# TensorE's three batch loops written out for four batches

## The chip, the cores and the metric

The kernel runs on one core of one Trainium2 chip. A core has five engines with an instruction stream each: TensorE (PE, matmuls; its weight loads are listed as PEld), VectorE (DVE), ScalarE (ACT), GpSimd (POOL), and SyncE (SP), which issues all DMAs here. They meet only at semaphores. The metric is the device time of one execution in microseconds, lower is better.

## The reference

Four residual layers work on an image tensor x of 4 batches, 48 channels and 256 x 256 pixels in float32. Each normalises its input by groups first.

```
# layer 0: channel attention
x = x + L0(gn(x))   # 1x1 conv to q,k,v; 3x3 depthwise; 48x48 attention over channels; 1x1 conv
# layers 1 and 2: recurrences over rows (down, up) and over columns (right, left)
x = x + L1(gn(x))   # each step: next = row + conv1d(previous, 5 taps) + bias
x = x + L2(gn(x))
# layer 3: gated feed-forward with a filter on 8x8 patches
h = depthwise3x3(einsum('bchw,oc->bohw', x, w_in));  x1, x2 = split(h)
y = einsum('bchw,oc->bohw', gelu(x1) * x2, w_out)
x = x + irfft2(rfft2(patches(y)) * fft_w)
```

The change is in layer 0 and layer 3: in the gram stage (q and k for all pixels and their products with each other, the sum of which is the attention's input), the value stage (v with the attention and the projection folded into its weights) and the gated stage (x1, x2, gelu, product, w_out).

## The kernel before

The stages run one after the other with a barrier between: weights, statistics, gram, attention, value; then twice statistics, down/up sweep, right/left sweep; then weights, gated, filter.

The three stages of the change are built alike. An image of a batch is cut into 32 strips of 8 rows. `RowStream` feeds them: SP loads 16 rows at a time; ScalarE normalises them (`norm`), and writes the strip rounded as `full_high` (L905); GpSimd forms sums of rows (L935) and the rest `full_low` (L941); SP then moves shifted copies of both within the on-chip memory by three DMAs each (L838 to L840). A strip has one of two slots, so a slot can be written again only when PE has finished the strip that was in it (`conved`). PE waits for the slot's high parts (`wait_high`, `next_high`), runs two of five passes, then waits for the low parts (`wait_low`, `next_low`), and goes on.

Gram stage (`gram_phase`): a strip is 4 pairs of rows, a pair is 20 matmuls (L1143) into one of three PSUM buffers; DVE combines the four sums into `rows` (L1169 to L1177) and tells by `evacuated`. One pair later PE multiplies these rows with themselves (`grams`, L1129). Every 32 pairs DVE folds the sum into `gram` (L1161, L1164; semaphore `folded`).

Value stage: a strip is two groups of 15 matmuls (L1348), DVE adds each group to the rows (L1374) and SP stores 16 rows at a time. At the end of a batch, SP issues the store of its last rows, behind a wait for DVE's `added`, before it goes on to the first strip of the next batch. DVE copies the next batch's weights (`w_set`).

Gated stage: a strip is two halves, each of three tiles with 20 matmuls (L1471). DVE and ScalarE make the hidden rows, PE projects a strip after it is done (`project`, L1454 and L1455), DVE copies that to `stage` (L1513, `moved`) and SP stores it. The last projection and the last store of a batch stand before anything of the next batch in the streams of PE and SP.

Each engine has a loop over the four batches (`Fori(0, B)`, for SP `Fori(0, B - 1)`) around the 32 strips, which are written out; a wait in it is against a value worked out from the loop's register. The loop's end is a compare-and-branch of the engine's sequencer, backward over the whole body. On PE the three loops are at L1133, L1336 and L1460; DVE's are at L1156, L1362 and L1524, SP's at L820.

Of the kernel before, what the change touches and what calls it, by code (L numbers as in the profile page):

```python
# [24 lines left out]
B, C, H, W = 4, 48, 256, 256  # L25
# [1058 lines left out]
def gram_phase(nc, src, scale, shift, weights, gram):  # L1084
# [4 lines left out]
    with Phase(nc, "qk") as ph:  # L1089
# [14 lines left out]
        @block.sync  # L1104
        def _(sp):
            rs.sync(sp, lambda b, hb: rs.wait_normed(sp, b, hb))
# [14 lines left out]
        @block.tensor  # L1121
        def _(pe):
            def grams(b, n):
                pe.wait_ge(evacuated, 3 + NPB * b + n + 1)
                if n % BODY == 0:
                    pe.wait_ge(folded, 1 + 4 * b + n // BODY)
                for j in range(4):
                    q = rows[n % 3][:, j // 2, (j % 2) * HID:(j % 2 + 1) * HID]
                    mm = nc.tensor.matmul(gsum[0:HID, 0:HID], q, q, start=(n % BODY == 0 and j == 0),  # L1129
                                          stop=(n % BODY == BODY - 1 and j == 3))  # L1130
                mm.then_inc(used, 1)

            with pe.Fori(0, B) as b:  # L1133
                for n in range(NPB):
                    u, pr = n // NP, n % NP
                    if pr == 0:
                        rs.wait_high(pe, b, u)
                    pe.wait_ge(evacuated, NPB * b + n + 1)
                    for t in range(4):
                        for j, (px, w, k) in enumerate(rs.passes(u, *weights)):  # L1140
                            if pr == 0 and t == 0 and j == LOW_FROM:
                                rs.wait_low(pe, b, u)
                            mm = nc.tensor.matmul(four[n % 3][t // 2][:, (t % 2) * QK_COLS:(t % 2 + 1) * QK_COLS],  # L1143
                                                  px[0:k, 4 * t + pr, 1:1 + PAIRS], w[0:k, t, :],
                                                  start=(j == 0), stop=(j == PASSES - 1))
                    mm.then_inc(rs.conved, 1)
                    if n >= 1:
                        grams(b, n - 1)
                grams(b, NPB - 1)
# [135 lines left out]
def value_phase(nc, src, scale, shift, w_v, dst, stats):  # L1285

    with Phase(nc, "va") as ph:
# [10 lines left out]
        @block.sync  # L1298
        def _(sp):
            def store(b, hb):  # L1300
                ph.hold(sp, added, 4 + NGB * b + 4 * (hb + 1))
                d = dst[hb][:, :, :, :, bass.ds(b, 1)].rearrange("wb hp wp c b s -> (wp c) (wb hp) (b s)")
                sp.dma_start(d, rs.raw[hb % 4][:, :].rearrange("p (k s) -> p k s", s=SUB)).then_inc(stored[hb % 4], 16)

            def before_load(b, hb):
                if hb >= 2:
                    ph.hold(sp, stored[(hb - 2) % 4], 16 + 64 * b + 16 * ((hb - 2) // 4) + 16)
                    ph.hold(sp, measured, NB + NB * b + hb - 1)
                else:
                    ph.hold(sp, stored[hb + 2], 16 + 64 * b)  # L1310
                    ph.hold(sp, measured, NB + NB * b + hb - 1)

            def store_before(b, hb):
                if hb >= 1:
                    store(b, hb - 1)

            rs.sync(sp, before_load, lambda b: store(b, NB - 1), store_before)
            for k in range(4):
                sp.wait_ge(stored[k], 16 + 64 * B)
# [13 lines left out]

        @block.tensor
        def _(pe):
            with pe.Fori(0, B) as b:  # L1336
                pe.wait_ge(w_set, len(WEIGHTS) * (b + 1))
                for g in range(NGB):
                    u, hp = g // NG, g % NG
                    if hp == 0:  # L1340
                        rs.wait_high(pe, b, u)
                    pe.wait_ge(added, NGB * b + g + 1)
                    n = 0
                    for i, (px, w, k) in enumerate(rs.passes(u, *current)):
                        if hp == 0 and i == LOW_FROM:
                            rs.wait_low(pe, b, u)
                        for dh in range(3):
                            mm = nc.tensor.matmul(sums[g % 4][0:C2, :],  # L1348
                                                  w[0:k, dh * 2:dh * 2 + 2, :].rearrange("p t n -> p (t n)"),
                                                  px[0:k, dh + hp:dh + hp + STRIP - 1:2, 1:1 + PAIRS],  # L1350
                                                  start=(n == 0), stop=(n == 3 * PASSES - 1))
                            n += 1
                    mm.then_inc(rs.conved, 1)
# [30 lines left out]
def gated_phase(nc, p, src, scale, shift, mixed):  # L1384
# [6 lines left out]
    with Phase(nc, "gf") as ph:  # L1391
# [26 lines left out]
        @block.sync  # L1418
        def _(sp):
            sp.dma_start(w_out[:, :, :], p["w_out"]).then_inc(w_in, 16)  # L1420
            def store(b, q):
                ph.hold(sp, moved, 2 + 2 * NSTRIP * b + 2 * QS * (q + 1))
                sp.dma_start(mixed[:, :, bass.ds(QB * b + q, 1), :].rearrange("p m q n -> p m (q n)"),
                             stage[q % 2][:, :, :]).then_inc(stored[q % 2], 16)

            def before_load(b, hb):
                rs.wait_normed(sp, b, hb)
                if hb >= 4 and hb % 2 == 0:
                    store(b, hb // 2 - 2)

            def last_stores(b):
                store(b, QB - 2)
                store(b, QB - 1)

            rs.sync(sp, before_load, last_stores)
            for k in range(2):
                sp.wait_ge(stored[k], 16 + 16 * QB * B // 2)
# [7 lines left out]
        @block.tensor  # L1445
        def _(pe):
            def project(b, s):

                pe.wait_ge(gated, 4 + NH * b + 2 * s + 2)
                for j in range(2):  # L1450
                    pe.wait_ge(moved, 2 * NSTRIP * b + 2 * s + j + 1)
                    for g in range(4):
                        o = px_sum[j][:, g * NC:(g + 1) * NC]
                        nc.tensor.matmul(o, hid_a[s % 2][:, 4 * j + g, :], w_out[:, 0, :], start=True, stop=False)  # L1454
                        mm = nc.tensor.matmul(o, hid_c[s % 2][:, 4 * j + g, :], w_out[:, 1, :], start=False, stop=True)  # L1455
                    mm.then_inc(projected, 1)

            pe.wait_ge(w_in, 16)
            pe.wait_ge(zeroed, 2)
            with pe.Fori(0, B) as b:  # L1460
                for h in range(NH):
                    u, j = h // 2, h % 2
                    if j == 0:
                        rs.wait_high(pe, b, u)
                    for n, tile in enumerate(TILES):
                        pe.wait_ge(taken, 3 * NH * b + 3 * h + n + 1)
                        for t in range(4):
                            for i, (px, w, k) in enumerate(rs.passes(u, *p["w_hid"])):
                                if j == 0 and n == 0 and t == 0 and i == LOW_FROM:
                                    rs.wait_low(pe, b, u)  # L1470
                                mm = nc.tensor.matmul(four[tile][t // 2][:, (t % 2) * HN:(t % 2 + 1) * HN],  # L1471
                                                      w[0:k, t, 128 * tile:128 * tile + 128],
                                                      px[0:k, 4 * t + 2 * j:4 * t + 2 * j + 2, 1:1 + PAIRS],
                                                      start=(i == 0), stop=(i == PASSES - 1))
                        mm.then_inc(rs.conved, 1)
                    if j == 0 and u:
                        project(b, u - 1)
                project(b, NSTRIP - 1)
# [370 lines left out]
```

## Time and profile before

| | |
|---|---|
| median of 3 runs | 11620.83 us (11619.16 to 11628.11) |
| profiled execution | 11619.18 us, its span 11617.4 us |
| PE busy | 10347.6 us, 89% |
| DVE busy | 7587.5 us, 65% |
| POOL busy | 5467.0 us, 47% |
| ACT busy | 3289.6 us, 28% |
| gram stage, PE's first to last matmul | 319 to 2084 us |
| value stage | 2158 to 3329 us |
| gated stage | 8644 to 11181 us |

The times of rows are microseconds from the start of the span. A busy time is what the instructions of an engine took together. "Idle before" is the time that the engine stood still ahead of an instruction, and behind the arrow is who ended it; "issue" means that no semaphore ended it. PEldq, DVEq and SPq are the sequencers of PE, DVE and SP: what stands there is no work of the engine.

### The profile page before, as it was taken

The page shows a single profiled execution, that of the slowest core. Times are in us where ns is not written, and L with a number is a line of the kernel's source. Part 1 is how long each engine was busy: PE and PEld are TensorE (multiplying, and loading weights), DVE is VectorE, ACT ScalarE, POOL GpSimd, SP SyncE. Part 2 cuts the span into 40 slices and gives each one's busy share as a digit, 9 for nine tenths or more (in the row PEclk, how much of TensorE's full clock was granted, in tenths as well). Part 3 has the DMA queues.
Part 4 walks back from the last instruction along what each step waited for, and adds up shares of the span by engine and source line. Part 5 has one row for each costly group of instructions (what it writes and reads, how often), then busy time and mean ns, then how long its engine had stood idle before and what let it go on. Part 6 is the DMA issues. An engine that isn't in the chain of part 4 may idle for free. (4 is left out here: it accounts for less than half of the span.)

```text
span 11617.4 us, 229342 instructions
## 1 busy us (share of the span) xinstructions
PE 10347.6 (89%) x76604; PEld 9514.8 (82%) x76604; DVE 7587.5 (65%) x19436; ACT 3289.6 (28%) x3654; POOL 5467.0 (47%) x5025
## 2 busy tenths in 40 slices
PE   0899999788879998999979998999959899898989
PEld 0899999555569998998879998988859899898964
DVE  6444444322248886878878886876658788787864
ACT  0222222222222353014422451045543233222210
POOL 0666666233335554555545554554434444444410
PEclk9999999899999999999989999997779999999999
DMA  9888888799976567769956567789967777777779
GB/s 177 143 145 147 143 148 145 141 195 193 191 157 176 139 179 161 181 152 213 199 142 177 138 181 162 177 172 217 206 132 124 120 120 126 118 122 117 124 214 364
DMA packets 1987203, 1910.07 MB, mean 164 GB/s; under 512 B 1236650, under 2 KB 1876496, under 8 KB 1914256
## 3 DMA queue, kind: packets, MB, share of 16 engines
q1 hardware_dynamic: 1986448, 1900.86, 79.1%
q8 instruction: 370, 6.06, 0.2%
q14 instruction: 385, 3.15, 0.1%
HBM read 781.57 MB, written 578.81 MB: 117 GB/s over the span
## 5 line engine op out<-in xcount | busy, mean ns | idle before, releaser
L741 POOL TENSOR_TENSOR rl_wide<-rl_wide,rl_state 96x512 f32<-96x512 f32 x510 | 818.2, 1604 | 779.4 <-ACT rl_state L655 779.4
L273 PE MATMUL du_sum<-du_high,sw_down_high 96*96 96x256 f32 x6132 | 1081.7, 285 | 61.1 <-DVE du_high L335 33.6
L273 PE MATMUL du_sum<-du_low,sw_down_high 96*96 96x256 f32 x6132 | 1115.6, 290 | 0.1
L273 PE MATMUL du_sum<-du_high,sw_down_low 96*96 96x256 f32 x6132 | 1074.8, 284 | 0.0
L1471 PE MATMUL gf_four<-gf_full_high,l_w_hid_full_high 128*128 128x256 f32 x3072 | 895.3, 291 | 110.1 <-DMA gf_left<-gf_full_high 109.8
L1471 PE MATMUL gf_four<-gf_full_low,l_w_hid_full_high 128*128 128x256 f32 x3072 | 884.0, 288 | 81.9 <-DMA gf_left<-gf_full_low 81.9
L935 POOL TENSOR_TENSOR gf_sums<-gf_block 96x520 f32<-96x520 f32 x512 | 602.3, 1205 | 688.2 <-DVE gf_hid_a L1555 681.6
L941 POOL TENSOR_TENSOR gf_full_low<-gf_sums,gf_full_high 96x2080 fp32r<-96x2080 f32 x128 | 595.5, 4652 | 634.1 <-DVE gf_hid_a L1555 629.1
L273 PEld LDWEIGHTS du_sum<-du_high,sw_down_high 96*96 96x96 f32 x6132 | 828.2, 164 | 69.0 <-DVE du_high L335 35.4
L1471 PE MATMUL gf_four<-gf_full_high,l_w_hid_full_low 128*128 128x256 f32 x3072 | 882.1, 287 | 0.0
L1471 PE MATMUL gf_four<-gf_left,l_w_hid_left_twice 128*128 128x256 f32 x3072 | 881.2, 287 | 0.0
L1471 PE MATMUL gf_four<-gf_left,l_w_hid_left_low 128*128 128x256 f32 x3072 | 879.5, 286 | 0.0
L346 POOL TENSOR_TENSOR du_low<-du_lines,du_high 96x128 fp32r<-96x128 f32 (+1 forms) x1024 | 614.8, 600 | 556.6 <-DVE du_lines L336 556.6
L346 POOL TENSOR_TENSOR rl_low<-rl_lines,rl_high 96x128 fp32r<-96x128 f32 (+1 forms) x1024 | 614.2, 600 | 548.2 <-DVE rl_lines L336 548.2
L346 POOL TENSOR_TENSOR du_low<-du_state,du_high 96x128 fp32r<-96x128 f32 x1020 | 613.4, 601 | 520.8 <-DVE du_state L336 520.8
L941 POOL TENSOR_TENSOR qk_full_low<-qk_sums,qk_full_high 96x2080 fp32r<-96x2080 f32 x128 | 595.2, 4650 | 531.9 <-ACT qk_full_high L905 531.9
L648 ACT COPY rl_sum<-rl_lines 96x512 f32<-96x512 f32 x510 | 302.9, 594 | 1864.7 <-PE rl_sum L282 1864.5
L273 PEld LDWEIGHTS du_sum<-du_high,sw_down_low 96*96 96x96 f32 x6132 | 828.8, 164 | 0.0
L273 PEld LDWEIGHTS du_sum<-du_low,sw_down_high 96*96 96x96 f32 x6132 | 792.9, 163 | 31.7 <-issue 0.5
L449 ACT COPY du_wide<-du_state 96x512 f32<-96x512 f32 x510 | 625.9, 1227 | 507.2 <-DVE du_state L336 507.2
L1170 DVE COPY qk_second<-qk_four 128x192 f32<-128x192 f32 x512 | 183.1, 358 | 875.3 <-PE qk_four L1143 875.3
L941 POOL TENSOR_TENSOR va_full_low<-va_block,va_full_high 96x1300 fp32r<-96x1300 f32 x128 | 380.6, 2974 | 794.5 <-ACT va_full_high L905 794.5
(219 smaller groups left out, 29990.3 us busy)
## 6 DMA issues: line engine op xcount, KB each, us to landing
du_wide<-x SPq DMA_DIRECT2D x32, 3072.0 KB, 17.0
up<-du_wide SPq DMA_DIRECT2D x32, 3072.0 KB, 20.9
rl_wide<-up SPq DMA_DIRECT2D x128, 768.0 KB, 16.1
rl_wide<-x SPq DMA_DIRECT2D x128, 768.0 KB, 16.7
x<-rl_wide SPq DMA_DIRECT2D x128, 768.0 KB, 13.4
down<-du_lines SPq DMA_DIRECT2D x28, 3072.0 KB, 23.7
du_lines<-down SPq DMA_DIRECT2D x28, 3072.0 KB, 16.4
right<-rl_lines SPq DMA_DIRECT2D x28, 3072.0 KB, 23.6
```

The source lines that it names most:

```text
L273: mm = self.nc.tensor.matmul(self.half_line(r, c), w[0:kk, k, :], x[0:kk, (r - 1) % RING, 2 * c:2 * c + 2, k:k + PAIRS], start=(n == 0 and ...
L346: self.nc.gpsimd.tensor_tensor(self.low_of(r, 2 * c, nb), state[:, 0:nb], self.high_of(r, 2 * c, nb), ALU.subtract)\
L449: nc.scalar.copy(result(k, r), by_sub_block(state[:, (TURN + r) % DEPTH])).then_inc(placed, 1)
L648: nc.scalar.copy(ch.line(t), lines[n % 2][:, at].rearrange("p b n -> p (b n)")).then_inc(ch.filled, 1)
L741: nc.gpsimd.tensor_tensor(at, at, by_sub_block(row), ALU.add).then_inc(placed, 1)
L935: last = g.tensor_tensor(self.sums4[:, 4 * t:4 * t + 4, :], d[x], d[y], op)
L941: g.tensor_tensor(self.full["low"][u % SLOTS][0:C2, :, :], rows, self.full["high"][u % SLOTS][0:C2, :, :], ALU.subtract).then_inc(self.res ...
L1170: nc.vector.tensor_copy(second[:, 0, :], m[2]).then_inc(mid, 1)
L1471: mm = nc.tensor.matmul(four[tile][t // 2][:, (t % 2) * HN:(t % 2 + 1) * HN], w[0:k, t, 128 * tile:128 * tile + 128], px[0:k, 4 * t + 2 * ...
```

## The change

The three `Fori` loops over the batches in PE's streams become Python loops. So PE's program for the four batches of each stage stands in one piece, without a branch, and its waits are against constants. Two waits that come together ahead of a matmul are then one instruction EVENT_SEMAPHORE and one wait on the matmul. The loops of the other four engines stay as they are.

```diff
--- before.py
+++ after.py
@@ -1130,7 +1130,7 @@
                                           stop=(n % BODY == BODY - 1 and j == 3))
                 mm.then_inc(used, 1)
 
-            with pe.Fori(0, B) as b:
+            for b in range(B):
                 for n in range(NPB):
                     u, pr = n // NP, n % NP
                     if pr == 0:
@@ -1333,7 +1333,7 @@
 
         @block.tensor
         def _(pe):
-            with pe.Fori(0, B) as b:
+            for b in range(B):
                 pe.wait_ge(w_set, len(WEIGHTS) * (b + 1))
                 for g in range(NGB):
                     u, hp = g // NG, g % NG
@@ -1457,7 +1457,7 @@
 
             pe.wait_ge(w_in, 16)
             pe.wait_ge(zeroed, 2)
-            with pe.Fori(0, B) as b:
+            for b in range(B):
                 for h in range(NH):
                     u, j = h // 2, h % 2
                     if j == 0:
```

On PE the end of a batch in the gram stage and what follows it stand so before (ISA are register instructions of the sequencer, `qk868_...` are the semaphores):

```order
L1124 ISA
L1129 MATMUL qk_gsum<-qk_rows 96x96 [waits qk868_evacuated]
L1129 MATMUL qk_gsum<-qk_rows 96x96 x3
L1133 REGISTER_ALU
L1133 COMPARE_AND_BRANCH
L53 UNCONDITIONAL_BRANCH
```

The branch goes back to the row of L1133 here, on PE at the loop's start:

```order
L1133 UNCONDITIONAL_BRANCH
L1133 ISA
L1138 ISA [waits qk868_next_high0]
L1143 MATMUL qk_four<-l_w_qk_full_high,qk_full_high 128x256 [waits qk868_evacuated]
L1143 MATMUL qk_four<-l_w_qk_full_low,qk_full_high 128x256
L952 ISA
L1143 MATMUL qk_four<-l_w_qk_full_high,qk_full_low 128x256 [waits qk868_next_low0]
```

After the change the first strip of the next batch follows the last gram on PE at once:

```order
L1129 MATMUL qk_gsum<-qk_rows 96x96 [waits qk868_evacuated]
L1129 MATMUL qk_gsum<-qk_rows 96x96 x3
L1143 MATMUL qk_four<-l_w_qk_full_high,qk_full_high 128x256 [waits qk868_evacuated,qk868_next_high0]
L1143 MATMUL qk_four<-l_w_qk_full_low,qk_full_high 128x256
L1143 MATMUL qk_four<-l_w_qk_full_high,qk_full_low 128x256 [waits qk868_next_low0]
L1143 MATMUL qk_four<-l_w_qk_left_twice,qk_left 128x256
```

The branch and the register instructions are gone; the matmuls and what they wait for keep their order. The first gram of the new batch, two pairs on, waits for DVE as before:

```order
L1143 MATMUL qk_four<-l_w_qk_full_high,qk_full_low 128x256
L1143 MATMUL qk_four<-l_w_qk_left_twice,qk_left 128x256
L1143 MATMUL qk_four<-l_w_qk_left_low,qk_left 128x256
L1129 MATMUL qk_gsum<-qk_rows 96x96 [waits qk868_folded,qk868_evacuated]
L1129 MATMUL qk_gsum<-qk_rows 96x96 x3
```

The rows of DVE, ScalarE, GpSimd and SP are the same in both programs.

## Rows read from the trace of the kernel before

**Rows 1.** Waits of PE in the gram stage: who for whom, us in total, times, longest.

```profile
PE qk_four L1143 <- issue: 19.1, 3, 6.8
...
PE qk_gsum L1129 <- DVE l_gram L1164: 16.9, 8, 2.1
```

**Rows 2.** Timeline of PE, first gram seam: start, us, engine, line, operation, [idle before].

```profile
760.07 0.92 PE L1129 MATMUL qk_gsum<-qk_rows 128*96 128x96 f32 x8 [1.28 <-DVE qk_rows L1177]
...
767.81 0.57 PE L1143 MATMUL qk_four<-l_w_qk_full_high,qk_full_high 128*128 128x256 f32 x1 [6.82 <-issue]
```

**Rows 3.** Gram loop's line on PE, all batches: duration ns min/median/max, first and last start.

```profile
L1133 PEldq COMPARE_BRANCH  x4: 83/6690/7358, 760.2 to 2083.1; - x4
```

**Rows 4.** Gram loop's line on DVE at the three seams: first instruction after the branch.

```profile
L1156 DVEq FUSED_REGOPS  x1: 62/62/62, 766.4 to 766.4; - x1
...
L1156 DVEq FUSED_REGOPS  x1: 63/63/63, 1209.3 to 1209.3; - x1
...
L1156 DVEq FUSED_REGOPS  x1: 63/63/63, 1652.6 to 1652.6; - x1
```

**Rows 5.** Timeline of DVE, evacuation of the first pair after seam 1.

```profile
772.58 0.36 DVE L1170 COPY qk_second<-qk_four 128x192 f32<-128x192 f32 x1 [11.05 <-PE qk_four L1143]
...
774.00 0.35 DVE L1177 TENSOR_TENSOR qk_rows<-qk_both,qk_four 128x192 f32<-128x192 f32 x1
```

**Rows 6.** Timeline of PE: gram matmuls after pairs 1 and 3, then after pair 3.

```profile
774.80 0.84 PE L1129 MATMUL qk_gsum<-qk_rows 128*96 128x96 f32 x8
...
780.93 0.50 PE L1129 MATMUL qk_gsum<-qk_rows 128*96 128x96 f32 x4
...
1224.06 0.33 PE L1129 MATMUL qk_gsum<-qk_rows 128*96 128x96 f32 x2
...
1665.23 0.50 PE L1129 MATMUL qk_gsum<-qk_rows 128*96 128x96 f32 x4
```

**Rows 7.** Stretches of PE: length, busy (count), granted clock, DMA share, GB/s.

```profile
768.00:772.00 4.00, 4.00 (x19) 0.50 1.03 173
550.70:554.10 3.40, 3.40 (x19) 0.51 0.82 130
441.90:445.30 3.40, 3.40 (x32) 1.00 0.99 186
```

**Rows 8.** Low parts in the gram stage: SP's last issue per strip; DMA issues and landing.

```profile
755.29 0.59 SPq L840 DMA_DIRECT2D qk_left<-qk_full_low  x1
...
767.36 0.51 SPq L840 DMA_DIRECT2D qk_left<-qk_full_low  x1
...
qk_left<-qk_full_low SPq DMA_DIRECT2D x128, 129.9 KB, 6.2
```

**Rows 9.** Value stage, first seam: PE's branch, then PE's next matmul.

```profile
L1336 PEldq COMPARE_BRANCH  x1: 3303/3303/3303, 2437.4 to 2437.4; - x1
...
2451.83 1.16 PE L1348 MATMUL va_sum<-va_full_high,va_w_full_high 128*96 128x512 f32 x2 [10.11 <-DMA va_left<-va_full_high]
```

**Rows 10.** Gated stage, first seam: PE's branch, SP's issues, PE's next matmul.

```profile
L1460 PEldq COMPARE_BRANCH  x1: 3503/3503/3503, 9263.3 to 9263.3; - x1
...
9267.32 0.62 SPq L1423 DMA_DIRECT2D mixed<-gf_stage  x1
...
9279.40 0.59 SPq L840 DMA_DIRECT2D gf_left<-gf_full_high  x1
...
9285.23 0.58 PE L1471 MATMUL gf_four<-gf_full_high,l_w_hid_full_high 128*128 128x256 f32 x1 [19.00 <-DMA gf_left<-gf_full_high]
```

**Rows 11.** Stretches of PE: the first and the second batch of the gram stage.

```profile
318.90:767.80 448.90, 407.63 (x3584) 0.98 0.87 148
767.80:1210.50 442.70, 407.40 (x3584) 0.98 0.86 145
```

**Rows 12.** Sweeps: instructions of one wait line on PE; from the page, matmuls behind it.

```profile
L270 PEldq EVENT_SEMAPHORE  x92: 51/51/51, 3377.6 to 7627.3; - x92
...
L273 PE MATMUL du_sum<-du_low,sw_down_high 96*96 96x256 f32 x6132 | 1115.6, 290 | 0.1
```

## Prediction

> **What bounds the kernel now.** The change touches TensorE (PE) alone, in three stages, so I first took the waits of PE in the gram stage [rows 1]. PE is the busy engine there. It waits for "issue", which means for no other engine and no DMA, just three times, 19.1 us together and at most 6.8. The timeline puts these at the seams between batches: PE's last matmul of a batch ends at 760.07 + 0.92 = 760.99, the first of the next starts at 767.81 [rows 2]. The rows of the loop's own line say why: the backward branch holds PE's sequencer for up to 7.36 us (median of four 6.69; the last one falls through in 0.08) [rows 3]. So there are three pauses whose cause the change removes. The two other loops have such branches too (3.3 and 3.5 us), but their seams are longer than the branch: 10.11 us of idle PE in the value stage and 19.00 us in the gated stage, both ended by a DMA [rows 9, 10]. The reader should see two kinds of seam: one that ends with the branch, and two that end with something else.
>
> By the Trainium skill ("Runtime: NRT & Kernel Launch", section Instruction fetch mechanics) a taken branch to code outside the fetched window waits for the fetch of its target; the trace agrees, with up to 7.36 us for the large gram body. By "Advanced Engine Details and Errata", section Control Flow Timing, a compare-and-branch costs about 108 ns; by that figure nine branches would be worth 1 us and the change nothing. The trace disagrees for these bodies.
>
> **Gram stage, three seams.** Removed: the pause. What is late next? Not the data of the first strip: the last DMA of its low part was issued at 755.29 and such a DMA lands 6.2 us later, so at 761.5 [rows 8]; PE would lose some 0.4 us there. Late next is VectorE (DVE). It has a loop of its own, which stays, and its sequencer is back only at 766.4, 1209.3 and 1652.6 [rows 4]. PE may run two pairs of rows ahead, then the gram matmuls of pair 0 need DVE's evacuation. From the first gram to the end of pair 3, two pairs and three grams, it is 780.93 - 774.80 = 6.13 us [rows 6], so two pairs without gram are over well before 761.0 + 6.1 = 767.1. DVE's evacuation takes from 772.58 to 774.00 + 0.35 = 774.35, so 1.77 us [rows 5]; with 0.1 to start and 0.05 to hand over I take 1.9. The end of pair 3 is what the next strip chain hangs on: it frees the slot for ScalarE, GpSimd and the DMAs of strip 2. So it moves
> - seam 1: from 780.93 to 766.4 + 1.9 + 6.13 = 774.4, gain 6.5;
> - seam 2: from 1224.06 to 1209.3 + 8.03 = 1217.3, gain 6.7;
> - seam 3: from 1665.23 to 1652.6 + 8.03 = 1660.6, gain 4.6.
>
> Sum 17.8 us. Strip 1 fits: its last low DMA, issued at 767.36, lands at about 773.6 [rows 8], and PE needs it after 774.4. This gain stays to the end of the stage, since PE, ScalarE, GpSimd and SP go in a ring of two slots that all shift together.
>
> Against it stands the clock. After the pause PE now runs at half clock: granted 0.50 at 768 to 772, 19 matmuls in 4 us [rows 7]. That is 1.2 instead of 2.4 GHz, and its end is part of the 780.93 above, so with the pause it would go. But the wait for DVE that I put in its place is 768.3 less about 765.8, some 2.5 us, and 3.3 us at the third seam. PE has waits of about that length today, for the fold of the gram (16.9 us in 8 waits, at most 2.1 each [rows 1]); behind the one at 549 the clock was granted at 0.51, behind the one at 442 at 1.00 [rows 7]. The slow stretch ran 19 matmuls where the fast one ran 32, so it costs 13 x 0.11 = 1.5 us. I count it in half of the first two seams and in most of the third: 1.5 x (0.5 + 0.5 + 0.7) = 2.5 us back.
>
> **Value and gated stages, six seams: 0.** In the value stage the branch ends at 2437.4 + 3.3 = 2440.7, while PE's last matmuls still run, and PE starts at 2451.83, when the high rows have landed [rows 9]. These are behind a store that SP holds until DVE has added the last group, then behind SP's own backward branch, which stays. In the gated stage the branch ends at 9263.3 + 3.5 = 9266.8. SP issues its last store at 9267.32, once DVE has copied PE's last projection, and the high rows' last DMA at 9279.40; PE starts at 9285.23 [rows 10]. The cover is 11 and 18 us deep. If it were gone, the branches would be worth up to 3.3 x 3 + 3.5 x 3 = 20 us, but nothing in this change moves SP, DVE, or what they wait for.
>
> **Waits against constants.** In the loop each wait is against a register, which an instruction of PE's sequencer computes; written out, these are gone, and 528 waits become an instruction of their own (EVENT_SEMAPHORE, 51 ns [rows 12]) (counted in the two programs as built). Both lie in the sequencer, beside queued matmuls: no wait for issue in the gram stage other than the seams [rows 1], and in the sweeps, where such instructions stand ahead of the low rows' matmuls today, the idle time before 6132 of them is 0.1 us [rows 12]. I take 0. Ends: all 528 on the path, 528 x 0.051 = 27 us slower; the other way, one such latency saved at the wait for high rows of each of the value stage's 128 strips, 128 x 0.05, so 6 us faster (the same strip mostly waits for its low rows afterwards, which eats it).
>
> **Sum.** -17.8 + 2.5 = -15.3 us. The profiled execution took 11619.2 us (span 11617.4), which gives 11603.9; the median of the three runs is 1.6 higher, so I predict 11605. That is 0.13%. What a measurement of this kernel can tell from no change is about 0.2%, 23 us; so the likeliest verdict is "same".
>
> **Bounds of the main term.** Above: if DVE's return did not bind at all, pair 3 would end after the 0.4 us for the low rows, two pairs (40 matmuls; at half clock one is 4.0 / 19 = 0.21 us [rows 7], so with some loss 0.12 at full, 4.8 us) and 6.13, so 11.3 us after PE's last gram: gains of 780.93 - 772.3 = 8.6, about 9 and about 7.5, together 25, more if DVE's refill was slowed by PE's at the same time. Below: a longer slow stretch at each seam and data late at strip 1 leave about 2 us a seam, 6 in all.
>
> **Rivals.**
> 1. More comes back. DVE's sequencer is away for 5 us at the gram seams, at the same time as PE's. If both refills share a path, DVE is back earlier, PE's stall is too short to drop the clock, and the gain goes to 25 us or somewhat over: 11595. For: the two are away at the same moment. Against: the DMA queues are loaded there anyway.
> 2. Nothing comes back: the pause let DMAs and ScalarE catch up, and the first strips of a batch are paced by them. Or the pause isn't the branch's. 11616 to 11621. Against: the branch row and the idle time agree to 0.5 us.
> 3. Slower: written-out code must be fetched once and is never reused; four times the length passes through the sequencer's buffer. Stalls of the size of the refill in the value stage, 3.3 us, would have to come twelve times (15.3 + 23 = 38 us) to turn the verdict: 11645 and more. The place would be where the DMA engines are fullest, the value stage. Against: batch 0 of each loop was entered from straight code and its body is far larger than what the short loops keep; the first gram batch takes 448.9 us with its start-up, the second 442.7, with equal busy PE (407.6, 407.4) [rows 11], so the body streams in without loss already. The skill's page on the runtime says in the same section that crossing a fetch block is "mostly hidden"; by it this rival is worth nothing.
> 4. The added EVENT_SEMAPHOREs on the path: up to +27 - 15, so 11632, at the far end.
>
> **Chances.** Forecast (gain of 6 to 23 us) 0.58, nothing (within 6 us) 0.17, more (over 23 us) 0.17, slower by over 23 us 0.06 for rivals 3 and 4, and 0.02 between. So faster by over 0.2% 0.17, within 0.76, slower 0.07. The range with 8 in 10: 11595 (rival 1) to 11617 (the edge of rival 2).
>
> **What would show it.** In the trace after: no wait for issue before PE's L1143 but the stage's start; at each gram seam two pairs straight away, then a wait of 2 to 3.5 us of the first gram matmul for DVE's rows; the end of pair 3 6.5, 6.7 and 4.6 us earlier against the start of the seam; a granted clock of 1.00 right after the seam and perhaps 0.50 for a few us after the wait. In the value and gated stages the seams are as long as before, 10.1 and 19.0 us. DVE, ScalarE and GpSimd have the same counts. Wrong would be: a new wait for issue inside a batch (rival 3), gated seams shorter than 19 us, or a start of the value stage that isn't about 15 us earlier.

## The result and the profile after

| | |
|---|---|
| before, median of 20 runs | 11629.55 us (11614.85 to 11659.36) |
| after, median of 20 runs | 11613.45 us (11588.02 to 11635.54) |
| ratio, 95% interval | 0.9984, 0.9976 to 0.9991 |
| profiled execution after, span | 11614.4 us (11617.4 before) |

The ratio is 18.6 us of 11629.55, with an interval of 10 to 28. That is a gain, but a smaller one than the 0.2% taken as the bound for a verdict. The spans of the two profiled executions differ by 3.0 us only. A single span can't carry this: the value stage, PE's first to last matmul, is 1170.9 us before and 1182.1 after, though nothing in its seams has changed (below). Over the profiles of this case the stages that nobody touched differ by up to 37 us (the last sweep ahead of the gated stage: 1472.5 to 1509.2). Over the same profiles the value stage itself takes 1164.5 to 1201.1 us; e1, e6 and e7, whose seams there are the ordinary 10 us, have the longest (1195.6 to 1201.1), and what sets that isn't known. So I read the gram stage and its seams, where the change has its place.

The waits of PE in the gram stage of the changed kernel (us in total, times, longest us), against [rows 1]:

```profile
PE qk_four L1143 <- DMA qk_left<-qk_full_low: 87.0, 75, 4.6
PE qk_four L1143 <- DMA qk_left<-qk_full_high: 24.8, 1, 24.8
PE qk_gsum L1129 <- DVE l_gram L1164: 17.7, 8, 2.2
PE qk_gsum L1129 <- DVE qk_rows L1177: 13.8, 7, 3.4
PE qk_gsum L1129 <- DVE l_gram L1161: 8.8, 4, 2.2
```

The three waits for "issue" are gone (19.1 us). The wait for DVE's rows (qk_rows L1177, 5.1 us in 4 waits before) has grown to 13.8 in 7: three new ones, of up to 3.4 us. The timeline of PE at the first seam shows one of them (start, us, operation; in brackets the idle time before):

```profile
762.67 0.25 PE L1129 MATMUL qk_gsum<-qk_rows 128*96 128x96 f32 x1
762.70 0.36 PE L1143 MATMUL qk_four<-l_w_qk_full_high,qk_full_high 128*128 128x256 f32 x1
...
771.09 0.92 PE L1129 MATMUL qk_gsum<-qk_rows 128*96 128x96 f32 x8 [3.37 <-DVE qk_rows L1177]
775.52 1.08 PE L1129 MATMUL qk_gsum<-qk_rows 128*96 128x96 f32 x8
778.85 0.84 PE L1129 MATMUL qk_gsum<-qk_rows 128*96 128x96 f32 x8
```

PE goes from the last gram into the new batch at once, computes two pairs, and then waits for DVE. What DVE did meanwhile:

```profile
763.20 0.26 DVE L1164 TENSOR_TENSOR l_gram<-qk_gsum,l_gram 96x96 f32 x1 [1.26 <-PE qk_gsum L1129]
769.27 0.36 DVE L1170 COPY qk_second<-qk_four 128x192 f32<-128x192 f32 x1 [5.82 <-issue]
...
770.68 0.35 DVE L1177 TENSOR_TENSOR qk_rows<-qk_both,qk_four 128x192 f32<-128x192 f32 x1
```

The 5.82 us "issue" on DVE is its own loop's branch. Its row says only 0.06 us (L1156, COMPARE_BRANCH); the time stands between that row and the next instruction, not in the row. From the end of PE's last gram of the old batch to the end of pair 3 of the new one (read, as in the prediction, at the start of the gram behind it) it is 15.93, 13.66 and 17.02 us at the three seams, where it was 19.94, 20.20 and 18.52. Together 46.6 against 58.7: 12.1 us gained.

The granted clock (us, PE busy, clock, DMA share, GB/s) behind the wait at the first seam and at the third:

```profile
772.50:775.60 3.10, 3.10 (x17) 0.52 0.08 13
...
1647.00:1653.30 6.30, 6.28 (x32) 0.50 0.47 78
1653.30:1657.00 3.70, 3.70 (x36) 1.00 0.00 0
```

Half speed (1.2 of 2.4 GHz) is there again, at two of three seams and not at the second (granted 1.00 at 1212 to 1214). The value stage's seams are 10.04, 10.09 and 9.99 us, the gated ones 18.97, 18.91 and 18.91, against 10.1 and 19.0 before [rows 9, 10]. Two rows of PE after the change, at the first value seam and the first gated seam:

```profile
2451.88 1.56 PE L1348 MATMUL va_sum<-va_full_high,va_w_full_high 128*96 128x512 f32 x3 [10.04 <-issue]
...
9291.17 0.58 PE L1471 MATMUL gf_four<-gf_full_high,l_w_hid_full_high 128*128 128x256 f32 x1 [18.97 <-DMA gf_left<-gf_full_high]
```

The first row is a trap. It says "issue" where before it said DMA, as if a stall of the code had come. It hasn't: the length is the same, and the last transfer of the strip's high rows is issued at 2447.82 and lands at 2451.79, 0.09 us before PE starts. In the written-out program one of the two waits ahead of a matmul is an EVENT_SEMAPHORE of its own; the trace shows no row for it here, so that it is what hides the DMA is inferred.

### The profile page after: what moved, and what is told of

The parts are those of the page before. It is cut to its first block and busy times, and to the rows that moved or that the text cites. A ratio compares the mean times of both kernels' runs of the same rounds, so it can differ in the third digit from the quotient of the medians.

```text
span 11614.4 us, 226623 instructions
## 1 busy us (share of the span) xinstructions
PE 10348.0 (89%) x76604; PEld 9508.1 (82%) x76604; DVE 7581.6 (65%) x19436; ACT 3286.9 (28%) x3654; POOL 5475.0 (47%) x5025
## 5 line engine op out<-in xcount | busy, mean ns | idle before, releaser
L1471 PE MATMUL gf_four<-gf_full_high,l_w_hid_full_high 128*128 128x256 f32 x3072 | 893.4, 291 | 107.0 <-DMA gf_left<-gf_full_high 106.8
L1471 PE MATMUL gf_four<-gf_full_low,l_w_hid_full_high 128*128 128x256 f32 x3072 | 881.9, 287 | 82.3 <-DMA gf_left<-gf_full_low 82.3
L1471 PE MATMUL gf_four<-gf_full_high,l_w_hid_full_low 128*128 128x256 f32 x3072 | 880.7, 287 | 0.0
L1471 PE MATMUL gf_four<-gf_left,l_w_hid_left_twice 128*128 128x256 f32 x3072 | 879.5, 286 | 0.0
L1471 PE MATMUL gf_four<-gf_left,l_w_hid_left_low 128*128 128x256 f32 x3072 | 877.8, 286 | 0.0
## 6 DMA issues: line engine op xcount, KB each, us to landing
x<-rl_wide SPq DMA_DIRECT2D x128, 768.0 KB, 13.6
```

## Experiments

Each was timed against the kernel before on the same chip: e1 to e4 on one, e5 to e8 on another, e9 and e10 on the first again, e11 and e12 on a third. PE's first to last matmul of the gram stage, and the three gram seams together (last gram to the end of pair 3), are from the profile of each.

**One part alone.** Of the diff of the change, e1 has its first hunk (`grams` and the pairs), e2 the other two.

> Only the gram stage's TensorE loop is written out; value and gated keep theirs. Theory (the whole gain is the three gram seams): as the changed kernel, 12 to 16 us faster than before, and the gram stage from TensorE's first to last matmul 8 to 16 us shorter than the 1765 us of before. Rival (part of the gain comes from the value and gated seams, or from waits against constants): under 8 us faster.

> The value and gated stages' TensorE loops are written out, the gram stage keeps its loop. Theory: the branches of 3.3 and 3.5 us are hidden, TensorE's idle time at these seams stays at 10.1 and 19.0 us, and the time is within 3 us of before. Rival (they are not quite hidden): up to 3.3 x 3 + 3.5 x 3 = 20 us faster. Rival (the waits as instructions of their own, or fetching straight code, cost something): slower by 5 us or more.

e1: ratio 0.9993 (0.9983 to 1.0004), some 8 us faster where 12 to 16 were expected; e2: 1.0003 (0.9990 to 1.0016). The ratios alone tell neither from nothing. The profiles do: in e1 no wait for issue, three seams of 47.0 us, gram stage 1758.0 us. In e2 the three waits for issue are as before:

```profile
PE qk_four L1143 <- DMA qk_left<-qk_full_low: 89.7, 74, 4.5
PE qk_four L1143 <- DMA qk_left<-qk_full_high: 25.1, 1, 25.1
PE qk_four L1143 <- issue: 18.6, 3, 6.8
```

Its seams are 58.7 us, the same as before, its value and gated seams 10.0 and 19.0. So all of the effect that can be seen comes from the gram stage.

**VectorE's loop too.** e3 is the change and this; e5 is the kernel before with this alone:

```diff
-            with dve.Fori(0, B) as b:
+            for b in range(B):
                 def fold
```

> The changed kernel, and VectorE's loop in the gram stage written out as well. Theory: what limits the seam after the change is VectorE's refill behind its own backward branch, on which TensorE's first gram of a batch waits 2.4 to 3.6 us, and the half clock after it. So these waits go, and the end of pair 3 comes 3 to 5 us earlier at each seam: 9 to 13 us faster than the changed kernel, 25 us faster than before. Rival (the rows of the next strips are the limit then): under 4 us faster than the changed kernel.

> The kernel before, with VectorE's loop in the gram stage written out and TensorE's loops all kept. Theory (two refills side by side, of which the longer one sets the seam): TensorE's pause of 5.7 to 6.8 us stays, from TensorE's last gram to the end of pair 3 it takes 18.5 to 20.2 us as before, and the time is within 5 us of before. Rival (the two engines' branches add up, or VectorE's refill makes TensorE's slower): 5 us faster or more.

e3: 0.9973 (0.9963 to 0.9984), seams 33.4 us, gram stage 1740.2. At its first seam PE waits for no one behind the last gram (at 758.92; pairs and grams in their usual step), nor at the third; at the second it waits 0.39 us for the low rows:

```profile
757.00 0.84 PE L1129 MATMUL qk_gsum<-qk_rows 128*96 128x96 f32 x8
758.92 0.92 PE L1129 MATMUL qk_gsum<-qk_rows 128*96 128x96 f32 x8 [1.08 <-DVE qk_rows L1177]
764.87 0.84 PE L1129 MATMUL qk_gsum<-qk_rows 128*96 128x96 f32 x8
767.92 0.84 PE L1129 MATMUL qk_gsum<-qk_rows 128*96 128x96 f32 x8
771.01 0.84 PE L1129 MATMUL qk_gsum<-qk_rows 128*96 128x96 f32 x8
```

e5: 0.9995 (0.9985 to 1.0006), seams 59.7 us, gram stage 1769.3: nothing. DVE's refill is worth 12 to 13 us at the seams once PE's is gone, and nothing before, since it lies beside PE's.

**The change again.** e4 is the changed kernel once more.

> The changed kernel once more, beside the three others. Theory: 12 to 18 us faster than before; TensorE waits for the branch nowhere, and at the three gram seams for VectorE's rows.

Ratio 0.9994 (0.9982 to 1.0007), seams 43.3 us, gram stage 1753.2, value and gated seams 10.0 and 18.9. The same kernel gave 0.9984 and 0.9994: a warning on how much one ratio says here, though the intervals overlap. Over all runs that keep PE's loop, with DVE's and SP's as before, the gram stage takes 1765.1 and 1773.4 us, and 1769.3 with DVE's out (e5). Over the three with PE's loop out and DVE's kept it is 1757.9, 1758.0 and 1753.2. The means differ by 12.9 us, and the seams' own sums (59.0 and 45.6) by 13.4.

**More branches.** e6 runs the gram loop of PE over half batches: eight bodies of half the length, seven taken branches. e7 has the same half batches written out. The edit in e6, with the semaphore counts and DVE's buffer numbers adapted (for e7 the first line is `for i in range(2 * B):`):

```diff
-            with pe.Fori(0, B) as b:
-                for n in range(NPB):
+            with pe.Fori(0, 2 * B) as i:
+                for n in range(HPB):
```

> The kernel before, with TensorE's gram loop over eight half batches in place of four batches, so that it branches back four times more, in the middle of batches, where VectorE has no branch; the last gram of a half is then done before the branch, as at a batch's end. Theory (a backward branch over such a body stops TensorE for 5.5 to 7.4 us and takes the clock down behind it): four more pauses, each some 9 us with the half clock and the early gram, so 30 to 40 us slower than before, and 40 to 50 us slower than the same order written out. Rival (the pause lets the rows of the next strips catch up, so it is given back): under 15 us slower than before.

> As the loop over half batches, but written out on TensorE: the early gram in the middle of a batch stays, no branch. Theory: the three seams gain 12 to 15 us, the four early grams cost up to 1.5 us each, so 6 to 13 us faster than before. Rival (the early gram is what the half loop costs): as slow as the half loop.

e6: 1.0026 (1.0015 to 1.0037), 30 us slower than before. e7: 0.9995 (0.9984 to 1.0007). Between the two the gram stage differs by 45.1 us (1806.9 and 1761.8). Of that 28.5 us lie at the seven places where a half ends (132.9 and 104.4 us from the last gram to the end of pair 3, together); the other 16.6 lie between them and weren't traced. The branches of e6, and its waits:

```profile
L1135 PEldq COMPARE_BRANCH  x8: 83/4594/6737, 542.6 to 2126.1; - x8
```

```profile
PE qk_four L1146 <- issue: 31.6, 7, 6.2
```

Seven pauses in place of three; each pause goes with a branch, and with the branch written out all are gone. In the mean a pause is 4.5 us here and 6.4 in the kernel before. But that is not the shorter body. The stretches of e6's branches, first three in the middle of a batch, then the three at a batch's end, and behind them one of each stage of the kernel before (length, PE busy, granted clock, DMA share, GB/s):

```profile
999.10:1003.90 4.80, 0.83 (x8) 0.80 1.18 202
1446.40:1450.30 3.90, 0.76 (x8) 0.85 0.75 164
1897.60:1901.40 3.80, 0.81 (x8) 0.78 0.71 160
771.30:777.40 6.10, 0.85 (x8) 0.66 1.16 195
1224.00:1229.60 5.60, 0.78 (x8) 0.79 1.23 202
1669.40:1676.10 6.70, 0.79 (x8) 0.62 1.25 203
```

```profile
760.20:767.60 7.40, 0.79 (x8) 0.65 1.23 189
2437.40:2440.70 3.30, 3.30 (x16) 1.00 0.04 9
9263.30:9266.80 3.50, 2.93 (x19) 0.76 0.02 5
```

The same jump over the same half body takes 3.8 to 4.8 us in the middle of a batch (4.3 at the fourth place, 542.6) and 5.6 to 6.7 at its end, near the 6.2 to 7.4 of the whole body. And the gated body, with 3840 matmuls in L1471 to the gram body's 2560 in L1143, has a branch of 3.3 to 3.6 us only. So the length doesn't follow the body's. It goes with how full the DMA engines are meanwhile: 0.02 to 0.04 in the value and gated stages, 1.16 to 1.26 at the ends of the gram stage's batches. VectorE's branch at the same place isn't the reason: in e5, without it, PE's branches take 6.5 to 7.7 us. No run changed the DMA traffic alone, so that this traffic lengthens the refill is suggested by the rows and not shown.

**All loops of the three stages.** e8 takes DVE's in all three stages and SP's out as well (the edit of SP's):

```diff
-        with sp.Fori(0, B - 1) as b:
+        for b in range(B - 1):
             self.sync_batch(sp, b, before_load, between, False)
```

> The changed kernel, and the loops over the batches of VectorE and SyncE in the same three stages written out too (ScalarE and GpSimd keep theirs). Theory: the value seam of 10.1 us shrinks by SyncE's refill of 3.1 us, three times; in the gated stage SyncE's first issue after its branch lasts 7.45 us, because the store before it fills the queue, so its refill of 3.0 us is hidden and the seam stays at 19.0 us. With the 25 us of the gram stage some 34 us faster than before. Rival (the gated seam shrinks by 3 us too): 43 us faster. Rival (in the value stage VectorE's weights or another engine take the place): 25 us faster.

0.9965 (0.9952 to 0.9977), gram stage 1738.5. But the value seams fell by 0.6 us only, to 9.4 to 9.6, and the gated by 0.25, to 18.75. That SP's refill is hidden in the gated stage was expected; at the value seam I had expected it to be worth its 3.1 us, and it is hidden there too. SP's queue at the first gated seam and the first value seam of e8 (start, length of the issue):

```profile
9254.01 0.59 SPq L1423 DMA_DIRECT2D mixed<-gf_stage  x1
9254.71 10.68 SPq L838 DMA_DIRECT2D gf_full_high<-gf_full_high  x1
9265.44 0.59 SPq L839 DMA_DIRECT2D gf_left<-gf_full_high  x1
```

```profile
2423.24 0.34 SPq L1303 DMA_DIRECT2D x<-va_raw  x1
2423.69 3.70 SPq L838 DMA_DIRECT2D va_full_high<-va_full_high  x1
```

And in the kernel before:

```profile
9271.26 7.45 SPq L838 DMA_DIRECT2D gf_full_high<-gf_full_high  x1
```

```profile
2442.68 0.33 SPq L1303 DMA_DIRECT2D x<-va_raw  x1
2446.48 0.54 SPq L838 DMA_DIRECT2D va_full_high<-va_full_high  x1
```

The issue right behind the batch's last store takes 10.68 us in the gated stage and 3.70 in the value stage. From the store's own issue to the end of the next one it is 11.4 us in e8 and 11.4 before (9267.32 [rows 10] to 9278.71), and 4.2 against 4.3 at the value seam. The end stays put, whether SP spends the time in a refill or in the issue. The kernel before shows the same without any edit: SP's loop runs over three of the four batches, so at the third seam its branch falls through, and there the issue takes the whole time and PE's seam is 18.99 us as at the others:

```profile
10548.19 10.51 SPq L838 DMA_DIRECT2D gf_full_high<-gf_full_high  x1
```

That points at the store ahead of them in SP's queue as what holds the first strip's rows. The next two runs move it.

**The store moved.** e9 is e8 with the last store issued behind the high and low transfers of the next batch's first strip; e10 is the same on the changed kernel with SP's loops out and DVE's kept:

```diff
                 sp.dma_start(left[at:at + C - (128 - C2), 0:n], ...)
+            if u == 0 and b and late:
+                late(b - 1)
...
-            def last_stores(b):
-                store(b, QB - 2)
-                store(b, QB - 1)
-            rs.sync(sp, before_load, last_stores)
+            rs.sync(sp, before_load, lambda b: store(b, QB - 1), early=lambda b: store(b, QB - 2))
```

> The kernel with PE's, VectorE's and SyncE's programs of the three stages written out (e8), and with SyncE's last store of a batch issued behind the high and low transfers of the next batch's first strip in place of ahead of them (in the gated stage the last of the two). Nothing else moves. Theory (at the value and gated seams TensorE waits for the first strip's rows, and these wait on SyncE's queue behind the store, which itself waits for the evacuation of the last blocks): the 9.5 us of PE at each value seam fall to about 5, and the 18.7 us at each gated seam to 4 to 8, together 3 x 4.5 + 3 x 12 = about 50 us less than e8, which is about 85 below the kernel before, near 11545. Rival (the rows are not what the seams wait for, or the store that now comes later holds a buffer and the wait comes back inside the first strips): the two seams keep more than two thirds of their length, or other waits grow by what they lose, and the time stays within 15 us of e8, near 11595.

> The changed kernel (PE's loops out, VectorE's kept) with SyncE's loops written out too and its last store of a batch moved behind the first strip's high and low transfers, as in e9. Theory: the gram seams stay as the change left them (14 to 17 us from PE's last gram to the end of pair 3), the gated seams fall as in e9 (by about 12 each), and the value seams fall less than in e9, to 7 to 9 us, since VectorE's own refill behind its branch then ends last: 3 x 12 + 3 x 2 = about 42 us less than the changed kernel, near 11572. Rival (VectorE's refill is hidden in the value stage too): the value seams are as in e9. Rival (the store's place is not what decides): within 10 us of the changed kernel.

e9: 0.9929 (0.9909 to 0.9949); e10: 0.9940 (0.9923 to 0.9958). In e9 the value seams are 5.38 us, and the gated ones are closed. The value seam of e9 now ends with DVE's copy of the weights; but in the gated stage half of the wait comes back one strip later:

```profile
2428.76 1.60 PE L1352 MATMUL va_sum<-va_full_high,va_w_full_high 128*96 128x512 f32 x3 [5.38 <-DVE va_w_left_low L1368]
...
9258.74 0.58 PE L1471 MATMUL gf_four<-gf_full_high,l_w_hid_full_high 128*128 128x256 f32 x1 [11.20 <-DMA gf_left<-gf_full_high]
9261.57 0.58 PE L1471 MATMUL gf_four<-gf_full_low,l_w_hid_full_high 128*128 128x256 f32 x1 [2.04 <-DMA gf_left<-gf_full_low]
```

In e8 the corresponding two waits are:

```profile
9271.84 0.58 PE L1471 MATMUL gf_four<-gf_full_high,l_w_hid_full_high 128*128 128x256 f32 x1 [18.75 <-DMA gf_left<-gf_full_high]
9276.84 0.58 PE L1471 MATMUL gf_four<-gf_full_low,l_w_hid_full_high 128*128 128x256 f32 x1 [4.21 <-DMA gf_left<-gf_full_low]
```

With both waits of a seam counted it is 13.2, 13.6 and 12.4 us in e9 and 23.0, 22.9 and 22.9 in e8: 10 us a seam, not the 12 expected. By the ratios e9 is some 42 us faster than e8 (on another chip) where about 50 were expected. That the store's place decides is shown by the move; the rival ("the wait comes back inside the first strips") holds for the other half. What holds the second strip wasn't tried. SP's queue in e9 shows the moved store and behind it, for the next strips, the same pattern:

```profile
9234.05 0.60 SPq L1427 DMA_DIRECT2D mixed<-gf_stage  x1
9234.76 10.64 SPq L811 DMA_DIRECT2D gf_raw<-x  x1
9245.51 4.18 SPq L840 DMA_DIRECT2D gf_full_high<-gf_full_high  x1
```

The long issue now falls on a load. Inside the batches the load behind a store is as long already (11.3 to 12.0 us, 23 times in e8). So a long issue behind a large store is the rule in this stage; what in the queue makes it long is argued from the trace alone. In e10 the gram seams are as in the change (14.5, 13.7, 15.1), the value seams 6.3, 6.3 and 7.1, so that DVE's loops cost 0.9 to 1.7 us there, less than expected (seams of 7 to 9).

**The two parts of the change, priced again without their cover.** e11 is e9 with PE's loops back in the value and gated stages, e12 is e9 with PE's loop back in the gram stage.

> e9 with one part of the change taken back: TensorE's loops over the batches in the value and the gated stage are there again (the gram stage's stays out). This prices these two edits where the wait that covered them is gone. Theory, from the kernel before: the gated branch began at 9263.3 and took 3.50 us, to 9266.8, while TensorE's last matmul ended at 9266.23; in the gram stage TensorE restarted 0.45 us after its branch, so a gated seam would be 1.0 to 1.3 us here where e9 has none. The value branch ended at 2440.7, before the last matmul's end at 2441.72, so the value seams stay at 5.4. Together 3 to 4 us, less than the ratio can tell, to be read from the seams. Rival (the refill takes the place of the wait in full): 3.3 to 3.7 us at each gated seam and as much more at each value seam, together about 20 us, near 11578.

> e9 with the other part of the change taken back: TensorE's loop over the batches in the gram stage is there again (value and gated written out, VectorE's and SyncE's loops out). This prices the gram edit where VectorE has no refill of its own. Theory: each gram seam gets back TensorE's pause of 6.2 to 7 us and up to 2 us at the lower clock behind it, from 11.3 us (last gram to the end of pair 3) to 18 to 20, three times: 21 to 26 us over e9, near 11582, the value seams at 5.4 and the gated ones without a pause. Rival (the change's 4 us a seam was all that the edit is worth): 12 us over e9, near 11570.

e11: 11539.16 us, ratio 0.9907 (0.9892 to 0.9921); e12: 11566.93, 0.9934 (0.9922 to 0.9946), on the same chip. e11's gated branch and what follows it:

```profile
L1460 PEldq COMPARE_BRANCH  x1: 3578/3578/3578, 9236.1 to 9236.1; - x1
```

```profile
9239.17 0.39 PE L1455 MATMUL gf_px_sum<-gf_w_out,gf_hid_c 128*128 128x96 f32 x2
9239.89 0.38 PE L1471 MATMUL gf_four<-gf_full_high,l_w_hid_full_high 128*128 128x256 f32 x1 [0.34 <-issue]
```

A branch of 3.58 us leaves PE idle for 0.34 us, and 0.48 and 0.74 at the other two seams. The sequencer reaches it at 9236.1, over 3 us before the last queued matmuls are done. And the waits one strip later take that up: all waits of a seam come to 12.9, 13.1 and 13.3 us, against 13.2, 13.6 and 12.4 in e9. The value seams are 5.55 us against 5.38; there a cover is left, since DVE's copy of the weights ends the seam 6 us after the branch is over. So the gated edit without its cover, and the value edit with half of it, are worth at most 1 us a seam, and in time nothing: e11's interval and e9's overlap, with e11 the lower. e12 shows the gram edit at its full price: three pauses (6.62, 6.29, 6.25 us), seams of 58.6 us against 34.0 in e9 and 34.7 in e11, and 27.8 us more than e11 in time, a little over the 17 to 23 that the two expectations make together. Against e9, which the expectation named, the seams give the 24.6 us forecast (21 to 26), but the time doesn't: 0.9934 to 0.9929 is some 6 us, below even the rival's 12, on different chips and with intervals that overlap over most of their length. The price of 24 us rests on the seams and on e11. The gram stage itself differs less (1753.5 against 1742.9 in e11): the profiled execution of e11 is among those whose first batch ran longer, 444.1 us against 437.4 to its last gram.

e11 is the fastest kernel here: 105 us under the kernel before at the medians, with the interval of its ratio 92 to 126 us.

## Why the prediction was right

**Which seams pay.** Gram yes, value and gated no: as forecast. e1 against e2 shows it by parts, and after the change the value and gated seams are the same to 0.1 us.

**What is late next.** DVE's own loop: shown by e3, where taking it away brings the seams from 45.6 us (mean of three profiles) to 33.4. The bound worked out for this case, 11.3 us a seam, was measured at 11.2, 11.4 and 10.8.

**The size.** Forecast were 17.8 us gained at the seams and 2.5 given back to the clock, net 15.3. The seams gave 12.1 in the profiled execution, 11.7 in e1 and 15.4 in e4, so 13.1 in the mean: the gain was sized a little too high. For the profiled execution two terms account for 2.5 of the 3.2 us missing. DVE came back 5.7, 5.0 and 5.5 us after its branch's row, where before it was 4.9, 5.0 and 5.5. At the first seam that is 0.8 us late, where I had moved its return of before over unchanged. And the half clock after the wait: at the third seam 32 matmuls ran at 0.50 and took 6.3 us, where 32 at full clock took 3.4 [rows 7], so 2.9 us lost; at the first 17 took 3.1, so 1.3 lost; at the second there was no half clock. Together 4.2, where I had priced 2.5. The sum was near, the spread over the seams was not: 4.0, 6.5 and 1.5 us, where each should have given 3.5 to 6.

**Does it last?** The prediction named a start of the value stage "that isn't about 15 us earlier" as a sign of being wrong. It starts 8.0 us earlier (2149.7 against 2157.7), since the four stretches between the seams are 4.9 us longer in this profile; in e4 it is 11.7. Over the three profiles with the change's gram stage and the three without, the stage differs by nearly what the seams do (12.9 and 13.4), so the gain stays in the mean; a single profile can't show it.

**The median.** 11605 against 11613.45. The kernel before came to 11629.55 over 20 runs where the three runs shown had 11620.83; this base accounts for the whole of the forecast's error of 8.5. The change itself was forecast at 15.3 to 15.8 and measured at 18.6 by the ratio (10 to 28). Some luck is in the number: with the base off by 8.7 us the median lies 3.6 us inside the upper end of the range, and e4 gave 7 us of gain by its ratio. What carries the account is the seams.

**The rivals.** Rival 1 (a shared path makes DVE faster back) falls: DVE's refill is no shorter without PE's beside it, and e5's pauses of PE without DVE's are no shorter either (7.19, 6.89, 5.99). A path shared with the data's DMAs isn't excluded; the branch rows of e6 speak for one. Rival 2 (the pause isn't the branch's, or lets others catch up) falls with e6 and e7: pauses come and go with the branches, and the time with them (35.6 us between the medians). Rival 3 (straight code stalls) is not seen: no wait for issue in any written-out gram stage, with four times the length, and e8 with all three engines' code straight is the fastest of those without a moved store. Rival 4 (the EVENT_SEMAPHOREs): the value and gated seams don't grow, and e2, which carries those of the two stages, is at 1.0003 with an interval that reaches from 12 us faster to 19 slower; a cost of some us in all can't be excluded by it. It carries only a part of the 528, but the changed kernel has them all: 13 us gained at the seams and 10 to 28 by the ratio leave no room for 27.

**What was wrong in the working.** The cover of the gated and value seams was described as "the last store, then SP's own backward branch". The branch has no share in it: with SP's loop written out (e8) the seams keep 9.5 and 18.75 us. The rows of before could have said so: at the third seam SP's branch falls through, and the seams are 10.0 and 18.99 us like the others. The conclusion of 0 was right for the reason of the store alone. And "if it were gone, the branches would be worth up to 20 us" was a bound far off: e11 puts it at 2 us in the gated stage and 0.5 in the value stage, because the sequencer runs ahead of the queued matmuls. Two small slips: from the first gram to the end of pair 3 there are two pairs and two grams, not three (the 6.13 us are right), and the third wait, put at 3.3 us, is 3.0 by the working of the first (the last gram ends at 1646.71); it measured 3.17.

## What to carry to other kernels

A backward branch over a large body cost here its own length (3.3 to 7.7 us) minus what the engine still had queued when its sequencer got there; look for the idle time behind it, not for the branch's length. Where two engines have such loops with the same seam, writing out one is paid only up to the other's return. And a long wait at a seam that names a DMA may be a place in the queue: see what was issued just ahead of it, since moving one store was worth 42 us here by the ratios (0.9965 to 0.9929), as much as all the loops together (41, 0.9965).

## What the runs showed of the hardware that was not expected

- DVE's refill has no row: its COMPARE_BRANCH reads 0.06 us and the next instruction of its sequencer comes 4.9 to 5.7 us later in the gram stage, with "issue" as releaser of the work behind it. PE's stands in the branch's row (up to 7.36 us [rows 3]).
- The length of a taken branch over a large body went with the DMA share and not with the body: 3.3 to 3.6 us in the gated stage at 0.02, 3.8 to 4.8 in the middle of e6's gram batches at 0.71 to 1.18, 5.6 to 7.4 at their ends at 1.16 to 1.26. SP and DVE agree: SP is away 5.2 to 5.4 us in the gram stage and 2.9 to 3.1 in the two others, DVE 4.9 to 5.5 and, in the gated stage, 2.7 to 2.9. The Trainium skill ("Advanced Engine Details and Errata", section Control Flow Timing) gives some 108 ns for a compare-and-branch; e6 against e7, 28.5 us at seven seams, shows that this can't be used for bodies of this size.
- A DMA issue in SP's queue can take long behind a large store: 10.68 us in the gated stage and 3.70 in the value stage at e8's first seams, where the strip's other transfers take 0.5 to 0.6.
- After waits of 3.4 and 3.2 us at the first and third seam the clock went to half, after 2.2 us at the second it stayed; in e3, with no wait over 1.1 us near the first seam, that seam runs in its usual step.
